# Three rounds of edge convolution on one NeuronCore: destination rows gathered in pairs for 62 of 98 groups of the first layer, copied by ScalarE and chosen by masks held in PSUM

**Profiler page.** How to read it: one execution, slowest core, us unless ns; L and a number is a source line. 1 busy time by engine, 2 the same in 40 slices (tenths; PEclk the granted TensorE clock), 3 DMA queues, 4 the chain that set the end, 5 groups by cost and what they waited for, 6 DMA issues and landing times.

```text
span 2275.3 us, 38392 instructions
## 1 busy us (share of the span) xinstructions
PE 1384.9 (61%) x6593; PEld 715.9 (31%) x6593; DVE 1220.6 (54%) x3085; ACT 1272.0 (56%) x2845; POOL 1678.5 (74%) x1778
## 2 busy tenths in 40 slices
PE   6840000008888888868888888868888888820000
PEld 2310000004444444434444444434444444410000
DVE  8970000004444444436666666656666666658877
ACT  7941100005655555545555555546666667668888
POOL 7777777777777777757777777757777777747776
PEclk9975555559999999989999999989999999965555
DMA  3269972233344334424444434435555555545555
GB/s 79 52 143 230 232 177 55 52 62 77 80 81 80 80 79 81 81 59 81 78 80 80 80 79 78 79 61 105 104 107 105 105 106 105 105 106 156 154 153 141
DMA packets 557275, 229.02 MB, mean 101 GB/s; under 512 B 463037, under 2 KB 527042, under 8 KB 557254
## 3 DMA queue, kind: packets, MB, share of 16 engines
q0 software_dynamic: 56448, 64.74, 18.4%
q1 hardware_dynamic: 298496, 78.63, 15.3%
q10 hardware_dynamic: 202310, 85.43, 14.2%
HBM read 137.27 MB, written 90.42 MB: 100 GB/s over the span
## 4 chain that ended last, share of the span: by engine, by line
POOL 50%; issue 30%; DMA 13%; DVE 3%; PE 2%; SPq 1%; POOLq 1%; DVEq 0%; ACT 0%; ACTq 0%
POOL rows L434 48%; DMA rows<-edge_rows,idx 8%; DMA idx<-start_of 2%; POOL rows L451 2%; DMA rows<-x_in,idx 1%; DMA idx<-dst_row 1%; DVE hidden L933 1%; PE feat_ps L537 1%; DVE hidden L953 1%; PE hidden_ps L595 1%; PE value_ps L563 1%; POOLq L274 0%; PE back_ps L576 0%; DVEq L933 0%; SPq L338 0%
## 5 line engine op out<-in xcount | busy, mean ns | idle before, releaser
L434 POOL DMA_INDIRECT rows<-edge_rows,idx x784 | 739.7, 944 | 267.5 <-issue 227.1
L595 PE MATMUL hidden_ps<-feat,w_sb 128*128 128x512 f32 x1176 | 587.9, 623 | 14.3 <-DVE feat L859 7.6
L537 PE MATMUL feat_ps<-ident,rows 128*128 128x128 f32 x1176 | 192.8, 287 | 554.7 <-DMA rows<-xi_rows 352.3
L434 POOL DMA_INDIRECT rows<-x_in,idx x392 | 375.5, 958 | 120.3 <-issue 115.2
L434 POOL DMA_INDIRECT rows<-node_table,idx x392 | 369.9, 944 | 119.5 <-issue 119.5
L685 ACT ACTIVATE value<-value_ps,b_sb 64x256 f32<-64x256 f32 x588 | 276.8, 471 | 297.9 <-PE value_ps L563 283.8
L701 ACT ACTIVATE hidden<-hidden_ps,b_sb 128x512 f32<-128x512 f32 x588 | 395.6, 687 | 58.5 <-PE hidden_ps L595 43.0
L677 ACT ACTIVATE feat<-feat_ps 64x512 f32<-64x512 f32 (+1 forms) x294 | 174.5, 594 | 420.9 <-PE feat_ps L537 392.6
L537 PEld LDWEIGHTS feat_ps<-ident,rows 128*128 128x128 f32 x1176 | 126.5, 142 | 790.1 <-issue 564.1
L859 DVE TENSOR_TENSOR_SCAN feat<-same_run,feat,feat_ps 64x512 f32<-64x512 f32 (+1 forms) x194 | 248.0, 1278 | 141.5 <-PE feat_ps L537 137.9
L563 PE MATMUL value_ps<-hidden,w_sb 128*64 128x256 f32 x2352 | 319.6, 392 | 0.4 <-ACT hidden L701 0.4
(11 more groups left out here) (92 smaller groups left out, 1109.5 us busy)
## 6 DMA issues: line engine op xcount, KB each, us to landing
edge_rows<-made_all ACTq DMA_DIRECT2D x392, 128.0 KB
rows<-edge_rows SPq DMA_DIRECT2D x196, 128.0 KB, 2.8
rows<-edge_rows,idx POOLq DMA_INDIRECT x980
node_table<-xt ACTq DMA_DIRECT2D x98, 132.0 KB
xi_rows<-rows SPq DMA_DIRECT2D x98, 128.0 KB, 2.4
xt<-x_in ACTq DMA_DIRECT2D x98, 128.0 KB, 2.9
rows<-xi_rows SPq DMA_DIRECT2D x98, 128.0 KB, 2.5
rows<-x_in SPq DMA_DIRECT2D x98, 128.0 KB, 2.1
```

The source lines that it names most:

```text
L434: pool.indirect_dma_start(out=places(k, t), out_offset=None, in_=table, in_offset=bass.IndirectOffsetOnAxis(ap=idx[k][:, t:t + 1], axis=0) ...
L537: last = pe.transpose(feat_ps[k % 2][:, t:G:T], rows[k][:, t, 0:2 * D], ident[:, :])
L595: pe.matmul(hidden_ps[:, h, :], w1_sb[:, l, h * P:(h + 1) * P], feat[b][:, :], start=True, stop=True).then_inc(hidden_made, 1)
```

**Old kernel.**

| what | value |
|---|---|
| time, median of 3 | 2278.16 us (2276.99 to 2278.34) |
| the profiled execution: time, span | 2277.2 us, 2275.3 us |
| busy PE / DVE / ACT / POOL | 61% / 54% / 56% / 74% |
| chain that ended last | POOL 50%, issue 30%, DMA 13% |
| DMA moved | 229.02 MB, mean 101 GB/s |

**Computes.**

```python
N = 50000; E = 50000; D = 64; L = 3          # dst is sorted, many edges share one dst
def _edge_conv(x, src, dst, w1, bb1, w2, bb2):
    xi = x[dst]
    xj = x[src]
    m = jnp.concatenate([xi, xj - xi], axis=-1)
    h = jax.nn.relu(m @ w1 + bb1) @ w2 + bb2
    agg = jax.ops.segment_sum(h, dst, num_segments=N)
    cnt = jax.ops.segment_sum(jnp.ones((dst.shape[0],), h.dtype), dst, num_segments=N)
    return agg / jnp.maximum(cnt, 1.0)[:, None]
for l in range(L):
    y = _edge_conv(y, src, dst, W1[l], b1[l], W2[l], b2[l])   # y starts as x; relu after the first two
out = _layernorm(x + y)
```

**Modification.** GpSimd gathers x[dst] ahead of layer 0 for EARLY = 36 groups only. During those groups of layer 0 a second table, next_rows, is made in 28 chunks: row j holds x[j] if node j has edges, and otherwise the x of the next node that has some. Each chunk is loaded by SyncE into `ahead`, completed by VectorE with two predicated copies under a mask put into a features' bank of PSUM, and stored. From group 36 on, one indirect DMA takes two rows of next_rows that stand one after the other (512 B for each partition), so a group's x[dst] takes two indirect DMAs, and its x[src] four as before. ScalarE lays the paired rows into the near half of the group's buffer; where edge t+1 has the same dst as edge t, VectorE overwrites the second row with the first, under a mask that it has put into the free features' bank.

The node table is built otherwise too: x is loaded into one large tile (`arena`) in seven pieces during the counting, the two places go through DRAM into the same layout, and seven stores write the table. The run masks (`same_run`) are loaded at group 35 of layer 0. Layers 1 and 2 and the last stage keep their instructions.

```diff
+PER = R // P            # 392
+PIECES = 7
+EARLY = 36
+SEGS = 7
+SEG = PER // SEGS
+NEXT = 2
+NEXT_CHUNKS = SEG // NEXT   # 28
+AHEAD = min(-(-(NEXT_CHUNKS + SLOTS) // SLOTS) * SLOTS, EARLY)
...
+        row_and_next = bass.AP(next_rows.tensor, 0, [[1, R * D], [1, 1]])
...
+        same_ps = [bank[:, 0:T // 2].bitcast(I32) for bank in feat_ps]
+        skip_ps = [bank[:, 0:SEGS * NEXT].bitcast(I32).rearrange("p (s r) -> p s r", s=SEGS) for bank in feat_ps]
...
 # SyncE, in layer 0
+                    if late:
+                        sp.dma_start(pair_idx[k][:, :], dst_word[:, cols(n)]).then_inc(pair_idx_loaded[k], 16)
+                    else:
+                        load_near(i, k)
+                    if l == 0 and late is False:
+                        c = n - SLOTS
+                        if not isinstance(c, int) or c < NEXT_CHUNKS:
+                            wait_alone(sp, ahead_made, c + 1)
+                            store_ahead(c, k)
+                        c, s, u = n - 1, slot_of(k, 1), slot_uses(i, k, 1)
+                        if not isinstance(c, int) or c < NEXT_CHUNKS:
...
+                            load_ahead(c, s)
...
 # GpSimd, in layer 0
+                        if l:
+                            edges_ready(l - 1)
+                        else:
+                            pool.wait_ge(node_stored, 16 * PIECES)
+                    if late:
+                        wait_alone(pool, pair_idx_loaded[k], 16 * (i - early_uses() + 1))
+                        for a in range(T // 2):
+                            pool.indirect_dma_start(
+                                out=paired_rows[k][:, 2 * a:2 * a + 2, :].rearrange("p a d -> p (a d)"), out_offset=None, in_=row_and_next,
+                                in_offset=bass.IndirectOffsetOnAxis(ap=pair_idx[k][:, 2 * a:2 * a + 1], axis=0))\
+                                .then_inc(paired[k], 16)
+                    wait_alone(pool, idx_loaded[k], 16 * (gathers_before(l, k) + i + 1))
+                    gather(k, table, far_half(l, k))
...
 # TensorE, in layer 0
+                        if late:
+                            pe.wait_ge(chosen, n - EARLY + 1)
+                        else:
+                            pe.wait_ge(near_loaded[k], 16 * (nears_before(l, k) + i + 1))
                         wait(pe, feat_copied, at + n - 1)
+                        if l == 0 and late is False and (not isinstance(n, int) or n <= NEXT_CHUNKS):
+                            wait_alone(pe, ahead_made, n)
...
 # ScalarE
+            for a in range(PIECES):
+                load_nodes(a)
+                with act.Fori(1 + a * SHARE, 1 + (a + 1) * SHARE) as i:
+                    signs(i)
...
+            act.dma_start(place_rows.rearrange("a (h c) -> h a c", c=G), place_of_rows[:, :, :]).then_inc(place_stored, 16)
+            act.wait_ge(place_stored, 16)
+            act.dma_start(place_n[:, :, :], place_rows.rearrange("a (p j) -> p a j", p=P)).then_inc(place_in, 16)
+            act.wait_ge(place_in, 16)
+            for a in range(PIECES):
+                act.wait_ge(x_in_arena[a], 16)
+                act.activation(node_rows[:, a * PIECE:(a + 1) * PIECE, D:W].bitcast(I32).rearrange("p j a -> p a j"),
+                               place_n[:, :, a * PIECE:(a + 1) * PIECE], ACT.Copy).then_inc(node_filled, 1)
+                act.wait_ge(node_filled, a + 1)
+                act.dma_start(by_part(node_table)[:, a * PIECE:(a + 1) * PIECE, :], node_rows[:, a * PIECE:(a + 1) * PIECE, :])\
+                    .then_inc(node_stored, 16)
...
+                    if l == 0 and exists(n + 1) and (late or (isinstance(n, int) and n == EARLY - 1)):
+                        s_next, use = (k + 1) % SLOTS, i + (k + 1) // SLOTS - early_uses()
+                        act.wait_ge(paired[s_next], 16 * (T // 2) * (use + 1))
+                        act.activation(near_half(0, s_next), paired_rows[s_next][:, :, :], ACT.Copy).then_inc(copied, 1)
...
 # VectorE
+                def make_ahead(n, i, k):    # at the end of a group's step, behind the scan
...
+                    wait_alone(dve, feat_copied, n)
+                    dve.tensor_copy(skip_ps[(k + 1) % 2], skipped[:, :].rearrange("p (s r) -> p s r", s=SEGS)
+                                    [:, :, bass.ds(SEG - (n + 1) * NEXT, NEXT)]).then_inc(skip_shown, 1)
+                    wait_alone(dve, skip_shown, n + 1)
+                    later = after_rows[:, :, :] if first else ahead[:, (k - 1) % SLOTS, :, 0, :]
+                    for r in range(NEXT - 1, -1, -1):
+                        dve.copy_predicated(ahead[:, k, :, r, :], skip_ps[(k + 1) % 2][:, :, r:r + 1].broadcast_to([P, SEGS, D]), later)                            .then_inc(ahead_step if r else ahead_made, 1)
...
+                    if late and exists(n):
+                        wait_alone(dve, copied, n - EARLY + 1)
+                        wait_alone(dve, feat_copied, n - 1)
+                        dve.tensor_copy(same_ps[k % 2], same_prev[:, bass.ds(n * T + 1, T // 2, 2)]).then_inc(same_shown, 1)
+                        wait_alone(dve, same_shown, n - EARLY + 1)
+                        dve.copy_predicated(near_half(0, k)[:, 1:T:2, :],
+                                            same_ps[k % 2].unsqueeze(2).broadcast_to([P, T // 2, D]),
+                                            paired_rows[k][:, 0:T:2, :]).then_inc(chosen, 1)
```

More of the change, by code:

```diff
@@ L131, in program @@
         pick = sb("pick", [NG, NG + 2], BF16)
[L132 to L137, removed]
+        pick_pair = carve((NG + 2) * D // 2, NG).bitcast(BF16).rearrange("k (a d) -> k a d", d=D)
+        early = sb("early", [P, SLOTS * SEGS * NEXT * D])
+        hi_i = early[:, 0:NG * T].bitcast(I32)
+        lo_i = early[:, NG * T:2 * NG * T].bitcast(I32)
+        hi = early[:, 2 * NG * T:3 * NG * T]
+        lo = early[:, 3 * NG * T:4 * NG * T]
+        oh_hi = early[:, 4 * NG * T:5 * NG * T].bitcast(BF16).rearrange("p (a t g) -> p a t g", a=2, t=OH // 2)
+        ahead = early[:, :].rearrange("p (k s r d) -> p k s r d", k=SLOTS, s=SEGS, d=D)
+        after_rows = sb("after_rows", [P, SEGS, D])
+        dst_word = sb("dst_word", [P, NG * T], I32)
         made_all = sb("made_all", [P, SLOTS * T * 2 * D])
@@ L153, in program @@
         lone = sb("lone", [NG, G // 2])
-        place_t = sb("place_t", [P, 2, NG, T])
+        place_of_rows = sb("place_of_rows", [NG, 2, G])
+        place_n = sb("place_n", [P, 2, PER])
+        has_n = sb("has_n", [P, PER])
+        skipped = sb("skipped", [P, PER], I32)
+        node_no = sb("node_no", [P, PER])
+        first_in = sb("first_in", [P, SEGS])
+        first_own = sb("first_own", [P, 1])
+        first_after = sb("first_after", [1, P + 1])
+        first_next = sb("first_next", [P, SEGS])
+        ones = sb("ones", [P, P])
+        after_row = sb("after_row", [P, SEGS], I32)
         own_scale = sb("own_scale", [P, NG * T])
@@ L273, in over_groups, with over_layer, gathers_before, nears_before @@
                     step(i, k)
-            with eng.Fori(first, NG // size) as i:
+            with eng.Fori(first, count // size - peel) as i:
                 for k in range(size):
                     step(i, k)
-            for n in range(NG // size * size, NG + lag):
+            for n in range((count // size - peel) * size, count + lag):
                 step(n // size, n % size)
+        def over_layer(eng, l, step, lag=0, first=1):
+            if l:
+                over_groups(eng, lambda i, k: step(i, k, False), lag=lag, first=first)
+                return
+            over_groups(eng, lambda i, k: step(i, k, False), first=first, count=AHEAD, peel=2)
+            if AHEAD < EARLY:
+                if AHEAD < EARLY - SLOTS:
+                    with eng.Fori(AHEAD // SLOTS, EARLY // SLOTS - 1) as i:
+                        for k in range(SLOTS):
+                            step(i, k, None)
+                for n in range(EARLY - SLOTS, EARLY):
+                    step(n // SLOTS, n % SLOTS, None)
+            with eng.Fori(early_uses(), NG // SLOTS) as i:
+                for k in range(SLOTS):
+                    step(i, k, True)
+            for n in range(NG // SLOTS * SLOTS, NG + lag):
+                step(n // SLOTS, n % SLOTS, True)
+        def gathers_before(l, k):
+            return early_uses() + l * uses(k)
+        def nears_before(l, k):
+            return early_uses() + (l - 1) * uses(k) if l else 0
+        def near_half(l, k):
+            return rows[k][:, :, xi_part(l)]
+        def far_half(l, k):
+            return rows[k][:, :, D:D + W] if l == 0 else rows[k][:, :, xj_part(l)]
         def wait_alone(eng, semaphore, value):
@@ L325, in _ @@
             sp.wait_ge(edges_in, 48)
+            sp.wait_ge(same_prev_made, 2)
             def first(i, k):
                 n = i * SLOTS + k
-                if exists(n) and not (isinstance(i, int) and i == 0):
-                    wait(sp, xi_stored[k], 16 * i)
```

(153 more changed lines are left out.)

148 lines of the change are left out of this document (96 added, 52 removed).

**Effect.** Faster: a run takes 3.0% less time than it did.

| | before | after |
|---|---|---|
| time, median | 2277.57 us (2276.66 to 2278.34, 4 runs) | 2209.39 us (2205.91 to 2211.13, 4 runs) |
| ratio after/before | | 0.9699, 95% interval 0.9682 to 0.9716 |
| profiled execution's span | 2275.3 us | 2208.8 us |
| GpSimd busy | 74% | 71% |

What follows compares the result with a forecast made beforehand. GpSimd's gathers bound the kernel to layer 0's end: start at 230 us, 225 us to 455, 468 us to about 925 against 984, some 7 us given back, later layers unchanged. Predicted 2226 us, range 2170 to 2275.

Steps and rivals of the forecast that it cites:

- 146 us for the gathers, if GpSimd never waited: Up to layer 0's end: 667 gathers instead of 784, 117 fewer at 1.25 us each, worth 146 us without waits.
- Layer 0 starts at 230 us, since the node table is still being written: Before layer 0: early gathers end near 195 us; places known near 147, DRAM 5, table's 13.2 MB 65 us; start 230.
- 6.6 us for each of 28 groups with a chunk, 225 us for all 36 groups: Layer 0's first part: chunk work of 1.8 us behind VectorE's scan makes 6.6 us, not 5.0; with 8 plain groups 225 us.
- GpSimd, not the copy chain, sets the pace of the paired groups, 7.5 us each: Layer 0's second part: chain of 6.1 us stays under GpSimd's 7.5; 62 x 7.55 = 468 us, to about 925 us.
- About 7 us for the boundary and the late load of the run masks: Boundary and late mask loads: give back some 7 us of the gain.
- The end of layer 0 before, 984 us: Kernel before: last x[src] gather of layer 0 near 984 us, against which about 925 us was forecast.
- The other side, saturation by the chunks' 0.92 MB for each group, and a copy chain near 9 us: Layer 0: chunk transfers saturate DMA and delay gathers, late groups' chain near 9 us, ending at 2310 us; slower 0.10.

**Why the prediction was right, and where its terms were off.**

The forecast was 2226 us, in 2170 to 2275; measured were 2209.4, 68.2 us less than before. The main cause is the one forecast. GpSimd's queue of gathers sets the time up to the end of layer 0, each gather takes 1.25 us of it, whether it fetches one row or two for each partition, and the change removes 117 of 784. Moving 28 groups back from pairs to single gathers, 56 gathers more, took the time from 2209.4 to 2271.0 us, so the rebuilt table by itself is worth little. It is needed all the same: before, its last store was issued at 321.1 us, and layer 0 now starts at 216.9 us.

- **146 us for the gathers, if GpSimd never waited.** Right: 117 x 1.2475 = 146.0. It does wait, as the forecast said, and 81 of the 146 us are lost up to the start of layer 1: 18.2 us before layer 0, 61.6 us in it and 1.4 us behind it.
- **Layer 0 starts at 230 us, since the node table is still being written.** It started at 216.9 us, and the step failed in both parts. The 13.2 MB were sized by the 205 GB/s of a stretch with rows of 256 and 264 B; the seven large stores were issued from 152.3 us and done at 187.9, in a stretch that moved 385 GB/s with the DMA engines 98% busy. The table was ready before GpSimd came to it. What stopped GpSimd was another transfer in the same stretch: a store of x[dst] rows issued at 159.4 us, whose buffer the next gather needs, was 28.1 us under way (the median of such stores in the kernel before is 2.4 us), and GpSimd waited 20.2 us, from 168.1 to 188.2 us. No run changed the table's stores, so that they are the cause is read from the trace and not shown. In six kernels that do the same work up to there, the changed one among them, this wait was 15.7 to 20.2 us long.
- **6.6 us for each of 28 groups with a chunk, 225 us for all 36 groups.** Right: 6.76 us from transposes to transposes as the mean of the 28 (6.68 in a typical one), and 219.7 us from the first x[src] gather to the first pair. The 1.8 us for the chunk behind the scan were 2.0: 0.16 + 1.46 us and gaps of 0.14 and 0.25. Without the two predicated copies the kernel took 2164.8 us.
- **GpSimd, not the copy chain, sets the pace of the paired groups, 7.5 us each.** Right as a mean: from the first pair to the last x[src] gather of layer 0 there were 485.6 us, less the one long wait 463.8, or 7.48 for each of 62 groups, and behind that wait GpSimd never stood over 0.3 us. The room that the forecast gave the chain, 6.1 us under 7.5, was not there in every group. The chain of hidden activations, ScalarE's copy (0.41 us), mask (0.16) and choice (0.31) took 6.31 us from transposes to transposes in one group (505.75 to 512.06 us) and 9.33 us in another (549.54 to 558.87). From 484 to 922 us the transposes waited for the choice in 40 of 58 groups and for gathers in 18; GpSimd, which works ahead of them in four buffers, was not held by it.
- **About 7 us for the boundary and the late load of the run masks.** Mis-sized for the load: the masks' load alone cost 21.8 us of waiting, since 6.4 MB were queued at once while gathers and 2 KB index loads went through the same DMA engines; the index load that GpSimd needed was 35.4 us under way. With the load spread in 16 pieces over the layer, the longest wait ahead of a paired gather was 0.3 us and the kernel took 2185.3 us.
- **The end of layer 0 before, 984 us.** Misread: the last x[src] gather was at 987.7 to 988.6 us. After, it ends at 922.2 us, 925 forecast. That this comes so close is luck in part: layer 0 started 13.1 us early and its first 36 groups took 5.3 us less than forecast, while its second part took 485.6 us in place of some 470, with the late load's wait in it. Of the 16.6 us by which the forecast was too cautious, this misreading is 4.6, the end of layer 0 itself 2.8, and the 7 us charged behind it, where nothing was lost in sum, most of the rest.
- **The other side, saturation by the chunks' 0.92 MB for each group, and a copy chain near 9 us.** The first did not come: with the chunks' order mended or their copies left out, the same transfers ran at 225 GB/s, 87 to 89% of the DMA engines' time, and GpSimd started 118 and 121 gathers in 150 us, where 120 are its full pace. The second came in single groups, not in the mean.

The loss that the forecast took as given, some 40 us in the first part of layer 0 (219.7 us for 144 gathers worth 180), is not the price of the work. VectorE's mask lies in the bank that TensorE's next transposes write, so TensorE must wait until the chunk is done. Moving the masks out of PSUM into an SBUF tile with the waits kept gave 2208.6 us; dropping the two waits that the bank needs gave 2166.9 us, with VectorE's instructions unchanged. The first 36 groups' gathers went from 220.1 to 184.1 us by that.

The page GPSIMD Engine Reference of the Trainium skill, section "Key points", says that GpSimd is the only engine for indirect DMAs. The trace agrees as far as it goes: all 1647 of the changed kernel, 144 + 7 + 392 + 124 + 784 + 196, are on that engine. The Trainium skill's page "DMA: Bandwidth & Descriptors", section "Queues, rings and completion order", says that each DMA engine goes round its queues and drains a packet of one before it switches. The trace agrees as to direction: the x[dst] store and the 2 KB index load were both issued by SyncE, and they held GpSimd for 20.2 and 21.8 us while ScalarE's queue moved contiguous pieces of 15 and 25 KB (56 rows of 264 B; half a row of masks). Neither the length of such a packet nor the order in which the queues were served was measured in any run here.

**What to carry to other kernels.**

Where one engine's queue of small gathers sets the time, fetch neighbouring rows together: a gather of twice the bytes cost the same 944 ns, and the gain is the count removed times the cost of one, less what the preparation makes that engine wait. Look for a scratch place that no other engine writes before using a "free" bank: the bank is free only in time, and the wait that keeps it so puts work that has slack on the critical chain (some 42 us of 146 here, 36 of them shown in the stage itself). Large loads or stores that nobody needs soon are issued in pieces while small transfers carry the critical path (24 us here, for one load).

**What was not expected of the hardware.**

- TensorE's granted clock was 0.84 from 445 to 905 us in the changed kernel, while TensorE was busy 302 of 460 us; in the layer behind, at 405 of 480 us busy (930 to 1410 us), it was 0.98. One group's four transposes took 0.65 us at 646.8 us and 0.99 us at 654.8. It cost nothing while GpSimd set the pace, but a chain that has 1 us of room at the higher of the two levels (1.2 and 2.4 GHz) has less at the lower: from 646.79 to 654.77 us a group took 7.98 us, and the next transposes waited for the choice.
- With the masks in SBUF and the waits dropped, gathers beside the predicated copies took up to 1387 ns. From 240 to 390 us they had a mean of 976 ns, against 944 for gathers elsewhere:

```profile
L578 POOL DMA_INDIRECT rows<-node_table,idx x118 | 115.1, 976 | 36.0 <-issue 34.8 <-DMA idx<-src_i 1.2
L1051 DVE COPY_PREDICATED early<-masks,early 128x448 f32<-128x448 int32 x50 | 33.4, 667 | 5.2 <-DVE masks L1046 0.2
```

  The Trainium skill's page "SBUF — State Buffer", section "Who interferes with whom", says that a VectorE instruction with at most one SBUF input, outside its two-port modes, does not contend with GpSimd. The trace agrees for the masks in PSUM, where no gather beside a chunk was over 952 ns. So the bank does buy something, 4.4 us of GpSimd's busy time over layer 0's x[src] gathers (374.3 against 369.9 us), and its order costs eight to ten times that. Whether a choice written for one SBUF input could have both was not tried.
